# Second slot pass with transposed outputs and projection, and a bias column

## What was changed

The output matmuls swap their operands: a tile of `Y` is stationary and the exponentials of 256 tokens stream (128 where a chunk is split), so the results and the gate `g_ffn` have the features on the partitions. The projection swaps too: `wout` is stationary, and 512 columns of `attT` stream for each of four groups. The bias becomes a column of `cols`, added by VectorE in the same operation that multiplies by the gate; the bias matmuls and `first_row` are gone. Each gated group is turned back by four TensorE transposes into PSUM, and VectorE adds it to the residual from there.

```diff
@@ -62,7 +62,7 @@
 PLAN_CHOSEN, PLAN_CELLS, PLAN_SOURCE, PLAN_EXPERTS, PLAN_POS = range(1, 6)
 
 
-COLS = ["bq0", "bq1", "bk0", "bk1", "bv0", "bv1", "b1q", "b1k", "b1v", "bgate"]
+COLS = ["bq0", "bq1", "bk0", "bk1", "bv0", "bv1", "b1q", "b1k", "b1v", "bgate", "bout"]
 COL = {n: i for i, n in enumerate(COLS)}
 
 
@@ -943,11 +943,9 @@
                 flat_ew = ew[:, :, :].rearrange("p n h -> p (n h)")
                 Y = s_att
                 attT = prod[:, 0, :, :].rearrange("p d n -> p (d n)").rearrange("p (b n) -> p b n", b=BATCH)
-                s2x = xn
-                s2 = prod[:, 1, :, :].rearrange("p d n -> p (d n)").rearrange("p (t d) -> p t d", t=NT)
+                s2T = prod[:, 1, :, :].rearrange("p d n -> p (d n)")
                 X2 = Z[:, 1, :].rearrange("p (j d) -> p j d", j=NPT)
                 centre = r("centre", [P, D])
-                first_row = r("first_row", [P, P])
                 replicate = r("replicate", [P, XPT, P])
                 inv_c = r("inv_c", [P, 2, SEQ // XPT])
 
@@ -961,13 +959,13 @@
                 E = (Z[:, :, :].rearrange("p k z -> p (k z)").rearrange("p (j q) -> p j q", j=NPT),
                      flat_ew[:, 0:NPT * CH].rearrange("p (j q) -> p j q", j=NPT))
                 esum = flat_ew[:, NPT * CH:(NPT + 2) * CH].rearrange("p (k q) -> p k q", k=2)
-                wout, b_out = (flat_ew[:, (NPT + 4) * CH + n * D:(NPT + 4) * CH + (n + 1) * D] for n in range(2))
+                wout = flat_ew[:, (NPT + 4) * CH:(NPT + 4) * CH + D]
 
                 room = lambda start, n: flat_ew[:, (NPT + 5 + start) * CH:(NPT + 5 + start + n) * CH].rearrange("p (j q) -> p j q", q=CH)
                 fours, twos, esum2 = room(0, 4), room(4, 2), room(6, 2)
                 QC = CH // XPT
                 den_c, inv_p = acc_p[:, 0, 0:QC], acc_p[:, 0, CH:2 * CH]
-                y_p = acc_p[:, 1, 0:2 * HOUT]
+                y_p = acc_p[:, 1, 0:CH]
                 acc_all = banks[:, 2:6, :].rearrange("p b q -> p (b q)").rearrange("p (d n) -> p d n", d=HD)
                 lgj = lg[:, :, :].rearrange("p b (j d) -> p (b j) d", d=D)
                 lgb = lambda n: lg[:, 2 + n % 2, :]
@@ -1024,7 +1022,6 @@
 
                         sp.wait_ge(y_prod, 4)
                         sp.dma_start(wout, a["w_out"]).then_inc(wout_loaded, 16)
-                        sp.dma_start(b_out, a["b_out"].broadcast_to([P, D])).then_inc(wout_loaded, 16)
 
                         sp.wait_ge(att_ready, 1)
                         sp.dma_start(att_d.rearrange("b h d n -> (b h) d n"), acc[:, :, :]).then_inc(att_stored, 16)
@@ -1042,8 +1039,6 @@
                         nc.gpsimd.tensor_scalar(centre[:, :], ident[:, :], -1.0 / D, None, ALU.add).then_inc(consts, 1)
                         link(nc.gpsimd.memset(brow, 0.0))
                         nc.gpsimd.memset(brow[:, :, 96:99], 1.0).then_inc(consts, 1)
-                        link(nc.gpsimd.memset(first_row[:, :], 0.0))
-                        nc.gpsimd.memset(first_row[0:1, :], 1.0).then_inc(consts, 1)
                         link(nc.gpsimd.memset(replicate[:, :, :], 0.0))
                         for g in range(XPT):
                             own = slice(g * SLOTS, (g + 1) * SLOTS)
@@ -1344,13 +1339,26 @@
                             sl = slice(h * BATCH // 2, (h + 1) * BATCH // 2)
                             nc.vector.tensor_tensor(attT[:, sl, :], attT[:, sl, :], gate[:, :].rearrange("p (b n) -> p b n", b=BATCH)[:, sl, :], ALU.mult).then_inc(gated, 1)
                         dve.wait_ge(silu2, 1)
-                        for n in range(GROUPS):
+
+                        def gate_outputs(n):
+                            sl = slice(n * BANK, (n + 1) * BANK)
                             dve.wait_ge(yb_out, NC + 2) if n == GROUPS - 1 else None
                             dve.wait_ge(proj, n + 1)
+                            nc.vector.scalar_tensor_tensor(s2T[:, sl], lg[:, n, :], cols[:, COL["bout"]:COL["bout"] + 1], spare[:, sl], ALU.add, ALU.mult).then_inc(sg_done, 1)
+
+                        def add_outputs(n):
+                            dve.wait_ge(s2_turned, n + 1)
                             sl = slice(GT * n, GT * n + GT)
-                            nc.vector.tensor_tensor(s2[:, sl, :], lg[:, n, :].rearrange("p (j d) -> p j d", j=GT), g_ffn[:, sl, :], ALU.mult).then_inc(sg_done, 1)
-                            dve.wait_ge(sg_done, n + 1)
-                            nc.vector.tensor_tensor(x_res[:, sl, :], x_res[:, sl, :], s2[:, sl, :], ALU.add).then_inc(fin, 1)
+                            nc.vector.tensor_tensor(x_res[:, sl, :], acc_p[:, 2 + n % 2, :].rearrange("p (j d) -> p j d", j=GT), x_res[:, sl, :], ALU.add).then_inc(fin, 1)
+
+                        gate_outputs(0)
+                        gate_outputs(1)
+                        add_outputs(0)
+                        gate_outputs(2)
+                        add_outputs(1)
+                        gate_outputs(3)
+                        add_outputs(2)
+                        add_outputs(3)
 
                     @block.tensor
                     def _(pe):
@@ -1466,18 +1474,18 @@
                         def spread(c, k):
 
                             pe.wait_ge(inv_c_ready, c + 1)
-                            pe.wait_ge(consts, 4)
+                            pe.wait_ge(consts, 3)
                             for g in range(XPT):
                                 last = nc.tensor.matmul(inv_p[:, g * QC:(g + 1) * QC], replicate[:, g, :], inv_c[:, k, :], start=True, stop=True)
                             last.then_inc(inv_ready, 1)
 
                         def outputs(c, k, tiles_of=(0, 1)):
                             pe.wait_ge(yb_out, c + 2)
-                            for t in tiles_of:
-                                for jj in range(NPT):
-                                    if t == 0 and jj % 4 == 0:
-                                        pe.wait_ge(ct, 4 * c + jj // 4 + 1)
-                                    last = nc.tensor.matmul(y_p[:, t * D:(t + 1) * D], E[k][:, jj, t * P:(t + 1) * P], Y[:, jj, :], start=jj == 0, stop=jj == NPT - 1)
+                            tokens = slice(tiles_of[0] * P, (tiles_of[-1] + 1) * P)
+                            for jj in range(NPT):
+                                if tiles_of[0] == 0 and jj % 4 == 0:
+                                    pe.wait_ge(ct, 4 * c + jj // 4 + 1)
+                                last = nc.tensor.matmul(y_p[:, tokens], Y[:, jj, :], E[k][:, jj, tokens], start=jj == 0, stop=jj == NPT - 1)
                             last.then_inc(yb_ready, 1) if 1 in tiles_of else None
 
                         pe.sem_inc(yb_out, 2)
@@ -1504,12 +1512,6 @@
                         spread(NC - 2, 0)
                         logits_b(NC - 1, 1, range(2, 8))
                         outputs(NC - 2, 0, (0,))
-                        pe.wait_ge(exb, 8 * NC)
-                        pe.wait_ge(att_ready, 1)
-                        pe.wait_ge(wout_loaded, 32)
-                        pe.wait_ge(consts, 3)
-                        for n in range(GROUPS):
-                            nc.tensor.matmul(lg[:, n, :], first_row[:, :], b_out.unsqueeze(1).broadcast_to([P, GT, D]), start=True, stop=False, skip_group_check=True)
                         denominators(NC - 1, 1)
                         spread(NC - 1, 1)
                         outputs(NC - 2, 0, (1,))
@@ -1518,13 +1520,20 @@
                             for jj in range(NPT):
                                 if jj % 4 == 0:
                                     pe.wait_ge(ct, 4 * (NC - 1) + 4 * t + jj // 4 + 1)
-                                last = nc.tensor.matmul(y_p[:, t * D:(t + 1) * D], E[1][:, jj, t * P:(t + 1) * P], Y[:, jj, :], start=jj == 0, stop=jj == NPT - 1)
+                                last = nc.tensor.matmul(y_p[:, t * P:(t + 1) * P], Y[:, jj, :], E[1][:, jj, t * P:(t + 1) * P], start=jj == 0, stop=jj == NPT - 1)
                         last.then_inc(yb_ready, 1)
-                        for t in range(NT):
-                            pe.wait_ge(gated, 1 if t < NT // 2 else 2)
-                            last = nc.tensor.matmul(lg[:, t // 4, (t % 4) * D:(t % 4 + 1) * D], attT[:, t // 2, (t % 2) * P:(t % 2 + 1) * P], wout,
-                                                    start=False, stop=t % GT == GT - 1, skip_group_check=True)
-                            last.then_inc(proj, 1) if t % 4 == 3 else None
+                        pe.wait_ge(wout_loaded, 16)
+                        pe.wait_ge(exb, 8 * NC)
+                        for n in range(GROUPS):
+                            pe.wait_ge(gated, 1 if n < GROUPS // 2 else 2)
+                            nc.tensor.matmul(lg[:, n, :], wout, attT[:, 2 * n:2 * n + 2, :], start=True, stop=True).then_inc(proj, 1)
+                        for n in range(GROUPS):
+                            pe.wait_ge(sg_done, n + 1)
+                            if n >= 2:
```

(11 more changed lines are left out.)

## The program it belongs to

```python
# _L1_attn_ref, its end
gate = _sigmoid(x @ w_gate + b_gate)
return gathered * gate @ w_out + b_out

# _L1_ffn_ref: 64 experts with 32 slots each, so 2048 slots
logits = (jnp.einsum('tzd,ed->tze', x, phi_w) + phi_b).reshape(t, z, n, p)
C = jax.nn.softmax(logits, axis=2)
...
Y_tilde = jnp.einsum('npd,ndH->npH', X_tilde, expert_w) + expert_b[:, None, :]
Y = jnp.einsum('tznp,npH->tzH', C, Y_tilde)

# the end of the second layer
g = _silu(_L1_ffn_ref(xn, ...))
x = x + s * g
```

## Baseline

| what | value |
|---|---|
| median of three runs | 519.76 us (518.55 to 519.94) |
| the profiled execution | 519.51 us, span 517.8 us |
| TensorE matmul busy | 433.8 us, 84% of the span |
| VectorE busy | 394.8 us, 76% |
| GpSimd busy | 328.9 us, 64% |
| ScalarE busy | 240.4 us, 46% |
| chain that ended last, by engine | GpSimd 30%, TensorE 16%, VectorE 10%, issue 6% |

### Its profile

One profiled execution on the slowest core, in us unless ns is written; L12 is line 12 of the kernel. 1 busy time (PEld: TensorE's weight loads), 2 busy tenths in 40 slices (PEclk: granted clock), 3 DMA queues, 4 the chain that ended last, 5 costly groups with the idle time before them and its releaser, 6 DMA issues.

```text
span 517.8 us, 8837 instructions
## 1 busy us (share of the span) xinstructions
PE 433.8 (84%) x2976; PEld 332.5 (64%) x2984; DVE 394.8 (76%) x687; ACT 240.4 (46%) x535; POOL 328.9 (64%) x241
## 2 busy tenths in 40 slices
PE   2967998978565567999999978669989999899995
PEld 2957897877453344555555534434878899798975
DVE  6484677552877649999999986979678678689884
ACT  1145566537752266666666656612623223223620
POOL 5407764526771059999999995200597898998400
PEclk9998999998976799999999999796989999899998
DMA  7813332311210069800000000000000000000042
GB/s 214 262 36 103 87 83 71 65 40 46 55 48 20 0 148 255 166 0 0 0 0 0 0 1 1 1 13 1 0 2 1 1 1 0 0 1 2 1 163 81
DMA packets 26601, 25.49 MB, mean 49 GB/s; under 512 B 3539, under 2 KB 22483, under 8 KB 26182
## 3 DMA queue, kind: packets, MB, share of 16 engines
q1 hardware_dynamic: 24294, 20.39, 14.8%
q0 software_dynamic: 2272, 4.66, 3.9%
HBM read 18.27 MB, written 6.76 MB: 48 GB/s over the span
## 4 chain that ended last, share of the span: by engine, by line
POOL 30%; PE 16%; DVE 10%; issue 6%; ACT 1%; POOLq 0%; DVEq 0%
POOL l_Z L1059 11%; POOL l_Z L1055 9%; POOL prod L1091 4%; PE l_banks L1480 3%; DVE l_banks L1302 2%; POOL l_ew L1080 2%; PE l_banks L1449 2%; PE l_banks L1452 2%; PE l_banks L1450 2%; PE l_banks L1451 2%; PE l_banks L1471 1%; PE l_banks L1521 1%; DVE prod L1252 1%; POOL l_ew L1082 1%; POOL qkT L1099 1%
## 5 line engine op out<-in xcount | busy, mean ns | idle before, releaser
L1382 PE MATMUL l_banks<-l_Z,l_xs 128*128 128x512 f32 x128 | 63.2, 616 | 7.2 <-POOL l_Z L1059 7.0
L1091 POOL TENSOR_TENSOR prod<-sc,l_v 128x2048 f32<-128x2048 f32 (+15 forms) x16 | 59.7, 3754 | 6.2 <-ACT sc L1199 3.1
L1055 POOL TENSOR_TENSOR l_Z<-l_Z,l_am 128x1024 f32<-128x1024 f32 x32 | 61.3, 1916 | 3.5 <-DVE g_ffn L1225 3.1
L1059 POOL TENSOR_TENSOR l_Z<-l_Z,l_sr 128x1024 f32<-128x1024 f32 x32 | 61.4, 1920 | 1.5 <-DVE l_sr L1231 1.5
L323 POOL DMA_INDIRECT l_xg<-l_x_d,l_source x39 | 38.1, 978 | 37.7 <-DVE l_source L737 17.2
L462 PE MATMUL l_lg<-l_xT,l_wj 128*128 128x128 f32 x312 | 43.7, 284 | 5.1 <-DVE l_fu L767 3.4
L1449 PE MATMUL l_banks<-xhl,ph 128*128 128x256 f32 (+1 forms) x128 | 47.4, 371 | 0.4 <-ACT l_ew L1188 0.4
L1134 ACT ACTIVATE l_Z<-l_Z 128x1024 f32<-128x1024 f32 x32 | 33.9, 1060 | 26.4 <-POOL l_Z L1055 26.4
L1370 PE MATMUL l_banks<-ph,l_xth 128*128 128x512 f32 x64 | 42.9, 671 | 2.6 <-DVE g_ffn L1225 2.6
L462 PEld LDWEIGHTS l_lg<-l_xT,l_wj 128*128 128x128 f32 x312 | 38.6, 195 | 9.4 <-DVE l_wj L773 6.8
L1127 ACT ACTIVATE l_Z<-l_banks 128x1024 f32<-128x1024 f32 x32 | 32.7, 1023 | 21.2 <-PE l_banks L1373 21.2
(11 more groups left out here) (311 smaller groups left out, 1142.6 us busy)
## 6 DMA issues: line engine op xcount, KB each, us to landing
l_y_d<-l_yo SPq DMA_DIRECT2D x39, 64.0 KB
x_res<-in_x SPq DMA_DIRECT2D x4, 256.0 KB, 3.7
qkT<-in_gating SPq DMA_DIRECT2D x1, 1024.0 KB, 8.0
qkT<-in_up SPq DMA_DIRECT2D x1, 1024.0 KB, 10.4
l_x_d<-xn SPq DMA_DIRECT2D x4, 256.0 KB, 6.6
prod<-in_phiT SPq DMA_DIRECT2D x1, 1024.0 KB, 4.8
a_v_d<-prod SPq DMA_DIRECT2D x1, 1024.0 KB, 3.8
l_v<-a_v_d SPq DMA_DIRECT2D x8, 128.0 KB, 5.0
```

Source lines behind the costliest of these rows:

```text
L1055: nc.gpsimd.tensor_tensor(zhalf(v), zhalf(v), over_slots(am, v), ALU.subtract).then_inc(zs, 1)
L1059: nc.gpsimd.tensor_tensor(zhalf(v), zhalf(v), over_slots(sr, v), ALU.mult).then_inc(dn, 1)
L1091: nc.gpsimd.tensor_tensor(prod[:, k, :, off:], sc[:, t:t + 1, off:].broadcast_to([P, HD, SEQ - off]), vv[:, :, 0:SEQ - off], ALU.mult).the ...
L1382: last = nc.tensor.matmul(acc_p[:, n, :], xs[:, k, :], Z[:, k, n * BANK:(n + 1) * BANK], start=False, stop=True, skip_group_check=True)
```

## Expected

The prediction took a chain of waits on which three engines take turns as the bound. Wide streams -0.2, dropped bias matmuls -0.35 and longer tail +2.1 summed to +1.55 us: 521.3 us, range 519.7 to 522.5.

## Measured

New time over old: 1.0078, so slower.

| | kernel before | changed kernel |
|---|---|---|
| median | 519.75 us (518.55 to 520.20, 6 runs) | 524.07 us (522.03 to 524.66, 6 runs) |
| profiled execution | 519.51 us, span 517.8 us | 522.03 us, span 520.3 us |
| TensorE matmul busy | 433.8 us | 427.4 us |

The ratio is 1.0078 with a 95% interval of 1.0056 to 1.0100: the change makes the kernel slower, though TensorE is busy for 6.4 us less. The profiled execution of the changed kernel was the fastest of its six. The two traces are compared from one point on, the start of VectorE's step that all later times hang on (345.51 us before, 344.42 us after), up to the end of the last addition.

What follows compares the result with a forecast made beforehand.

Steps and rivals of the forecast that it cites:

- the longer tail: After the last outputs: four groups projected, gated, turned back and added, first transpose behind all projections; end near 517.1, about 2.1 us later.
- Wide streams gain little: Output matmuls: 256-column streams shorten a chunk by about 0.25 us; 0.2 us counted once, for the one chunk on the chain.
- The rival, that every chunk lies on the path: All seven chunks of outputs give 0.25 us each, 1.75 instead of 0.2, leaving about 519.8 us; no chance of its own given.
- Dropping 3.44 us of bias work gains 0.35 us: Before the last denominators: VectorE's sums end at 494.69 us and still hold them; half can run earlier, gaining about 0.35 us.
- TensorE will stand idle in the freed time: Where the 3.44 us of bias matmuls stood, TensorE idles; the gain is about 0.35 us.

## Afterwards

### Why the prediction was wrong

The main cause of the outcome is TensorE's clock. The bias matmuls were 3.44 us of work in a stretch where TensorE would otherwise have waited for VectorE's last sums. Without them it was idle for 2.9 us, and behind that the granted clock was 0.50 of 2.4 GHz, so the spread of the last reciprocals and the half chunk of outputs behind it took 8.45 us, with the reciprocals ahead of them and ScalarE's step behind, instead of 5.81: a loss of 2.64 us on the chain of waits that ends last. With filler matmuls of the same length in the gap the changed kernel took 520.13 us instead of 522.86; the kernel before with nothing but the bias matmuls taken out took 522.34 us instead of 519.99.

The forecast was 521.3 us, a loss of 1.55 us; measured were 524.07 us against 519.75, a loss of 4.3 us, and in later runs 522.86 against 519.99, a loss of 2.9. Both lie above the forecast range of 519.7 to 522.5. That the kernel would get slower was forecast, but mostly for another reason than the one that made it so: it rested on the longer tail alone, and with filler matmuls in the gap, where the long tail stays, the ratio to the kernel before was 1.0004 (0.9989 to 1.0019), no loss that the times resolve. The steps, one by one:

- **Wide streams gain little: right.** The forecast gave 0.2 us for the one chunk of outputs on the chain, from 112 ns for 128 columns in the narrow form against 107.5 in the widest. The chunk went from 7.18 to 6.94 us, up to the next denominators. Both forms stream the same 8192 columns, as 64 records of 128 or 32 of 256, and half as many records did not halve the time. The rival, that every chunk lies on the path and gives 0.25 us, did not come: the stretch with the first four chunks became 0.15 us shorter, not 4 x 0.25 = 1.0.
- **Dropping 3.44 us of bias work gains 0.35 us, since VectorE's sums hold the denominators: right as to the denominators.** Half of them ran ahead of the sums, and the stretch up to the last reciprocals became 0.27 us shorter.
- **"TensorE will stand idle in the freed time": right, and here the prediction failed.** It put what the idle time costs behind it at nothing, without a reason, and let everything behind the gap go on at full speed. The runs showed a granted clock of 0.50 there; the spread took 1.97 us instead of 1.10, and the 32 output records behind it 5.41 instead of 3.64. The term that it left out is 2.64 us, larger than the whole forecast loss.
- **The tail: right in mechanism, too large in size.** Forecast 2.1 us longer, measured 1.56 (6.40 to 7.96 us), in all traces with the new tail. The first transposes did stand behind all four projections (509.53 to 512.97 us), but the turn of a group added less than estimated: the first group's addition started 0.47 us after the projections instead of 0.8. From there to the end it took 4.05 us, against the 4.2 of the forecast. VectorE waited 1.40 us for the first transposes and 0.16 us for the last, the timeline of the changed kernel shows (here the first):

```profile
513.44 0.69 DVE L1352 TENSOR_TENSOR x_res<-l_banks,x_res 128x512 f32<-128x512 f32 x1 [1.40 <-PE l_banks L1535]
```

With the terms as measured (first chunks, the chunk on the chain, the way to the last reciprocals, the low clock, the tail) the sum is -0.15 - 0.24 - 0.27 + 2.64 + 1.56 = +3.54 us, between the two measured losses. What remains of them is no larger than what one kernel varies by: two executions of the changed kernel differed by 2.2 us, all of it ahead of the matmuls that the change touches.

The risk could have been read from the kernel before. Its windows have a stretch in the same pass where TensorE waited and then ran slowly, in both kernels alike (columns: length, busy us of PE, PEld, DVE, ACT, POOL, then the granted clock, DMA share and GB/s):

```profile
442.00:446.00 4.00, 2.35 (x32) 1.89 (x23) 2.66 (x2) 1.58 (x3) 4.00 (x2) 1.00 0.00 0
446.00:450.00 4.00, 3.96 (x21) 3.68 (x21) 2.36 (x3) 0.50 (x1) 4.00 (x2) 0.57 0.00 0
450.00:454.00 4.00, 4.00 (x35) 3.65 (x35) 4.00 (x3) 2.29 (x5) 4.00 (x2) 1.00 0.00 0
```

The timeline names the wait (start us, us, engine, line, operation, and in brackets the idle time before it and its releaser):

```profile
446.04 1.56 PE L1471 MATMUL l_banks<-l_inv_c,l_replicate 128*128 128x64 f32 x8 [1.68 <-DVE l_inv_c L1311]
```

After 1.68 us of idle TensorE the same eight spread matmuls took 1.56 us there and 1.10 elsewhere, and a group of four logits matmuls behind them 0.88 us from start to start (447.36 to 448.24 us) instead of 0.48 (450.45 to 450.93 us). After the longest wait near that pass, 3.50 us up to 349.4 us, the granted clock was 0.50 from there to 357.4 us. But not every wait ended so. After 1.85 us of idle TensorE the clock stayed at 1.00 (a line of the timeline, then one of the windows):

```profile
311.41 1.96 PE L1382 MATMUL l_banks<-l_Z,l_xs 128*128 128x512 f32 x4 [1.85 <-POOL l_Z L1059]
311.40:314.00 2.60, 1.96 (x4) 0.65 (x4) 0.69 (x2) 2.60 (x1) 1.80 (x1) 1.00 0.00 0
```

So the trace before did not settle what a gap of 2.9 us would do, but a forecast that opens one right ahead of such a spread had reason to count with what follows at up to twice the time: by estimate up to 1.10 + 3.64 = 4.74 us more, where 2.64 came. The Trainium skill, page "TensorE: Matmul & The Clock Gate", section "HAM oscillation — how this bites in real kernels", describes matmul bursts that start cold because TensorE waited between them. By that section, this case agrees as to the cold start, with a wait for VectorE's sums instead of a DMA. It differs in length: the waits drawn there are of about 3 to 5 us, and here 2.9 us, and 1.68 us in the kernel before, were followed by the low clock.

What stays open: with filler matmuls in the gap, the longer tail less the small gains should show as about 1.1 us, and the measured ratio of 1.0004 (0.9989 to 1.0019) puts it at 0.2 us, with about 1.0 us as the upper end. The tail's 1.56 us is seen in the traces and not resolved in the times. It is open, too, why the clock fell after some of the shorter waits and not after others.

### What to carry to other kernels

Before taking work off an engine, see what the engine will do in the freed time. If it then waits for another engine and its next work is on the path, the gain is only what that wait leaves, and for TensorE the idle stretch can cost more than the work did: here the kernel before without its 3.44 us of bias matmuls was 2.35 us slower. Look in the trace before for places where TensorE waited about as long and read from them at what clock it went on; look at several, since one wait of 1.68 us was followed by the lower clock and one of 1.85 us was not. Where the lower one is a risk, put independent matmuls into the gap, or keep the old ones: here filler of the same 3.44 us took the changed kernel from 522.86 to 520.13 us.

### What the runs showed of the hardware

- In the changed kernel the granted clock read 0.98 in the idle window from 490.3 to 493.1 us and 0.50 in the windows from 493.2 to 499.2 us, so the low clock was met by the work that resumed. In the kernel before it was also met after a shorter wait, 1.68 us at 444.4 to 446.0 us, but not after one of 1.85 us at 309.6 to 311.4 us.
- In fp32, 32 records of 256 columns took 6.91 us and 64 records of 128 columns 7.15 us: doubling the streamed width, at the same 8192 columns, saved 3%.
- The fp32 transposes, four in 0.45 to 0.67 us on the chain, were cheap beside the projection in wide form, 3.44 us for four groups. That is as long as the bias matmuls of the kernel before took, also 8 records of 512 columns.
